# Moving the residual addition of a quantised convolution from GpSimd to VectorE

## The chip, the cores and the metric

The kernel is one program on one core of a Trainium2 chip. The core has TensorE (PE in the profile, PEld for its weight loads), VectorE (DVE), ScalarE (ACT), GpSimd (POOL) and SyncE (SP, which here only issues transfers), and 16 DMA engines that move data between HBM and the on-chip memory. The metric is the device time of one execution in microseconds; the table below gives the median of three.

## The reference, cut to what matters

Four layers follow each other on an input of 32 samples, 16 channels and 256 x 256 pixels. Each normalises its input by groups, convolves it 3 x 3 and adds the result to the input. The change lies in the last layer alone, the quantised one:

```python
def _L3_conv_ref(x, weight_int8, scale_weight, bias):
    n = 2.0 ** (ACTBIT - 1) - 1.0
    x_cl = jnp.transpose(x, (0, 2, 3, 1))
    scale_input = jnp.max(jnp.abs(x_cl)) / 2.0 ** (ACTBIT - 1)
    x_q = jnp.round(jnp.clip(x_cl / scale_input, -n, n))
    ...
    acc = lax.conv_general_dilated(x_q, w_hwio, window_strides=(1, 1), padding=((1, 1), (1, 1)), ...)
    out = acc * (scale_input * scale_weight) + bias
    return jnp.transpose(out, (0, 3, 1, 2))
...
x = x + _L3_conv_ref(_gn(x), L3_conv_weight_int8, L3_conv_scale_weight, L3_conv_bias)
```

## The kernel before

The program runs stage by stage: convolutions 0 and 1, the frequency layer, small stages that work out group parameters and the quantiser's scales, and last `quantised_convolution`, which reads `x3` from HBM and writes the output. A sample is held as 128 partitions (16 channels by 8 rows) by 32 row blocks of 256 pixels. The last stage takes it in **quads** of four row blocks: `NQ` = 8 quads a sample, 256 quads in all, 128 x 1024 elements each (512 KB in f32). The loops are unrolled over `TWO` = 16 quads (two samples).

What happens to a quad k, by engine and line of the kernel before:

- SyncE, L1389: loads it into `xs` (16 slots), 8 quads ahead (`AHEAD_X`).
- ScalarE, L1436 (`scale`): normalises and scales it from `xs` into `xf` (2 slots).
- VectorE, L1475 and L1479: rounds and clips it in two instructions over 1024 elements a partition, the second of which writes bf16 `xq`. L1479 waits for L1475 by a semaphore.
- SyncE, L1398 (`halos`): two transfers of 32 KB each bring the first and last row of each block from `xq` to the halo tile `hq`.
- TensorE, L1496 and L1500: two halves of six matmuls each. The convolution of quad k needs the halos of quads k-1, k and k+1, so it waits for VectorE to have finished quad k+1 and for the halo transfers of that quad.
- ScalarE, L1444 (`output`): brings each half from PSUM to `ys` (4 slots of a quad), scaled, with the bias.
- GpSimd, L1466: adds the input, `ys` = `ys` + `xs`, half a quad (128 x 512) an instruction.
- SyncE, L1405 (`store`): stores the quad from `ys`.

There is no scheduler: each engine runs its list in the order in which the code writes it, and semaphores hold the lists together. The helper `stage` puts work of quad k - lag into step k. So ScalarE's step k is `scale(k)` and then `output(k - 4)` (`LAG` = 4), and SyncE's step k is `halos(k)`, `store(k - 5)` and `load(k + 8)`. VectorE's list before holds the two rounding instructions of a quad and nothing else.

```python
            def step(u, k, first, last):
                stage(scale, u, k, 0, first, TWO)
                stage(output, u, k, LAG, first, TWO)
```

Of the kernel before, what the change touches and what calls it, by code (L numbers as in the profile page):

```python
# [19 lines left out]
T, C, H, W = 32, 16, 256, 256  # L20
# [3 lines left out]
NQ = NB // CB  # L24
# [6 lines left out]
LEVELS = 127.0  # L31
# [7 lines left out]
ROUND = float(1.5 * 2 ** 23)  # L39
# [4 lines left out]
ALU = mybir.AluOpType  # L44
# [97 lines left out]
def hold(engine, sem, value, gate):  # L142

    engine.wait_ge(sem, value)  # L144
    engine.sem_inc(gate, 1)
# [17 lines left out]
def steps(step, lag, n, ends):  # L163


    def body(u, last):
        for k in range(lag, n):
            step(u, k, False, last)
        for k in range(lag):
            step(u if last else u + 1, k + n if last else k, False, last)  # L170
        ends(u)
    for k in range(lag):
        step(0, k, True, False)
    return body


def stage(fn, u, k, lag, first, n):

    if 0 <= k - lag < n:
        fn(u, k - lag)  # L180
    elif k < lag and not first:
        fn(u - 1, k - lag + n)
# [1169 lines left out]
def quantised_convolution(nc, gate, x, y, wq, par, out_scale, out_bias):  # L1352
# [6 lines left out]
    SLOTS, BANKS = 4, 8  # L1359
    TWO = 2 * NQ  # L1360
    XS, LEAD = TWO, 3
    LAG = LEAD + 1
    AHEAD_X = 8
    FREE = 2 * NQ
    POS = NB + 2
    columns = [(slice(1, W), slice(0, W - 1)), (slice(0, W), slice(0, W)), (slice(0, W - 1), slice(1, W))]
    with ExitStack() as ctx:  # L1367
        def sb(n, shape, dt=F32):
            return ctx.enter_context(nc.sbuf_tensor(f"qc_{n}", shape, dt))

        def sem(n):
            return ctx.enter_context(nc.semaphore(f"qc_{n}"))
        xs, ys = sb("xs", [128, XS, CB, W]), sb("ys", [128, SLOTS, CB, W])
        xf = sb("xf", [128, 2, CB, W])
        xq, hq = sb("xq", [128, NQ, CB, W], BF16), sb("hq", [128, 2, POS, W], BF16)
# [4 lines left out]
        scaled, rounded, quant = sem("scaled"), sem("rounded"), sem("quant")  # L1380
        conv_done, evac, added = sem("conv_done"), sem("evac"), sem("added")
# [3 lines left out]
        @block.sync  # L1385
        def _(sp):
            def load(u, k):
                hold(sp, added, (u * TWO + k) * 2 + 2, gate)
                sp.dma_start(xs[:, k], x[u * 2 + k // NQ, :, CB * (k % NQ):CB * (k % NQ) + CB, :]  # L1389
                             ).then_inc(loaded[k], 16)  # L1390

            def halos(u, k):

                e, q = k // NQ, k % NQ
                hold(sp, quant, u * TWO + k + 1 + 2, gate)
                for side in range(2):
                    to = CB * q if side else CB * q + 2
                    sp.dma_start(hq[16 * side:16 * side + 16, e, to:to + CB].rearrange("p b w -> p (b w)"),  # L1398
                                 xq[slice(0 if side else R - 1, 128, R), q].rearrange("p b w -> p (b w)")
                                 ).then_inc(halo_done[q], 16)  # L1400

            def store(u, k):
                q = k % NQ
                hold(sp, added, (u * TWO + k + 1) * 2 + 2 * XS, gate)
                sp.dma_start(y[u * 2 + k // NQ, :, CB * q:CB * q + CB, :], ys[:, k % SLOTS]  # L1405
                             ).then_inc(stored[k % SLOTS], 16)

            def step(u, k, first, last):
                stage(halos, u, k, 0, first, TWO)
                stage(store, u, k, LAG + 1, first, TWO)  # L1410
                if k + AHEAD_X < TWO:
                    load(u, k + AHEAD_X)
                elif not last:
                    load(u + 1, k + AHEAD_X - TWO)

            for k in range(AHEAD_X):
                load(0, k)
            sp.wait_ge(cleared, 1)
            body = steps(step, LAG + 1, TWO, lambda u: None)
            with sp.Fori(0, T // 2 - 1) as u:  # L1420
                body(u, False)
            body(T // 2 - 1, True)
            for slot in range(SLOTS):
                sp.wait_ge(stored[slot], (T * 2 + 1) * 16)
# [31 lines left out]

        @block.gpsimd
        def _(pool):
            pool.sem_inc(added, 2 * XS)
            nc.gpsimd.memset(hq[:], 0.0).then_inc(cleared, 1)  # L1460
            with pool.Fori(0, T // 2) as u:
                for k in range(TWO):
                    for j in range(2):
                        hold(pool, evac, (u * TWO + k) * 2 + j + 1 + BANKS, gate)
                        to = ys[:, k % SLOTS, 2 * j:2 * j + 2, :]
                        nc.gpsimd.tensor_tensor(to, to, xs[:, k, 2 * j:2 * j + 2, :], ALU.add).then_inc(added, 1)  # L1466

        @block.vector
        def _(dve):
            dve.sem_inc(quant, 2)  # L1470
            with dve.Fori(0, T // 2) as u:  # L1471
                for k in range(TWO):
                    at = u * TWO + k
                    dve.wait_ge(scaled, at + 1)
                    nc.vector.tensor_scalar(xf[:, k % 2], xf[:, k % 2], ROUND, ROUND + LEVELS, ALU.add, ALU.min  # L1475
                                            ).then_inc(rounded, 1)
                    dve.wait_ge(rounded, at + 1)
                    dve.wait_ge(conv_done, (at - NQ) * 2 + 2 + FREE)  # L1478
                    nc.vector.tensor_scalar(xq[:, k % NQ], xf[:, k % 2], ROUND - LEVELS, ROUND, ALU.max, ALU.subtract  # L1479
                                            ).then_inc(quant, 1)  # L1480

        @block.tensor
        def _(pe):
# [102 lines left out]
```

## Time and profile before

| | |
|---|---|
| time, median of 3 runs | 7124.9 us (7122.92 to 7131.94) |
| the profiled execution | 7120.41 us, span 7118.6 us |
| last stage, from its first load to the end of the span | 6233.17 to 7118.6 us, 885 us |
| TensorE, VectorE, ScalarE, GpSimd busy, share of the span | 89%, 75%, 50%, 33% |

The shares are means over stages that differ. The last stage, an eighth of the span, is read apart; its steady part goes from about 6300 us to 7078 us, where the last load is issued, and behind that the pipeline drains.

### The profile page before, as it was taken

What the parts mean: (1) busy time and instruction counts of PE and PEld (TensorE: products, weight loads), DVE (VectorE), ACT (ScalarE), POOL (GpSimd) and SP (SyncE); (2) the same over time, 40 slices, a digit from 0 to 9 for tenths busy, and PEclk for the clock granted to TensorE, in tenths of its full rate; (3) what the DMA queues carried; (4) which work ended last, traced back from release to release, by engine and by line L of the source; (5) the groups of instructions that cost most, each with busy time, mean ns of one, the idle gap of its engine ahead of it and who ended that gap; (6) DMA issues with size and microseconds to landing.
All of it is one profiled execution on the core that took longest, in us unless ns stands there. A gap on an engine that the chain in (4) does not pass through costs nothing. (4 is left out here: it accounts for less than half of the span.)

```text
span 7118.6 us, 184044 instructions
## 1 busy us (share of the span) xinstructions
PE 6303.2 (89%) x64176; PEld 4153.2 (58%) x64240; DVE 5306.7 (75%) x7952; ACT 3570.5 (50%) x5017; POOL 2372.5 (33%) x2204
## 2 busy tenths in 40 slices
PE   5899899996999999999269999999999999878887
PEld 2334343443666666666158888888888888723333
DVE  4777777774555555555678888888888888889998
ACT  6777777753333333333023333333333333367777
POOL 2000000001000000000145554555455555389999
PEclk9999999998999999999679999999999999989999
DMA  4666666654555555555058878878877888789998
GB/s 164 206 213 208 205 211 212 203 175 157 183 183 183 183 179 184 182 183 177 25 115 162 156 159 156 160 157 159 159 158 160 159 157 163 137 299 331 332 333 308
DMA packets 1011200, 1341.65 MB, mean 188 GB/s; under 512 B 652460, under 2 KB 657582, under 8 KB 1010478
## 3 DMA queue, kind: packets, MB, share of 16 engines
q1 hardware_dynamic: 861230, 897.17, 50.0%
q10 hardware_dynamic: 149504, 437.14, 18.1%
q8 instruction: 431, 7.06, 0.4%
q14 instruction: 35, 0.29, 0.0%
HBM read 542.88 MB, written 536.87 MB: 152 GB/s over the span
## 5 line engine op out<-in xcount | busy, mean ns | idle before, releaser
L479 PE MATMUL c_ps<-c_xp,c_wt 128*128 128x512 f16 (+1 forms) x9216 | 2176.5, 381 | 133.0 <-DMA c_hp<-c_xp 74.7
L479 PEld LDWEIGHTS c_ps<-c_xp,c_wt 128*128 128x128 f16 x9216 | 899.6, 101 | 1124.2 <-issue 97.9
L701 DVE SCALAR_TENSOR_TENSOR c_ys<-c_ps,c_xs 128x512 f32<-128x512 f32 x1024 | 684.5, 687 | 769.8 <-PE c_ps L485 769.5
L1033 PE MATMUL fl_pm<-mix,fl_z 128*128 128x128 f16 (+1 forms) x24576 | 1160.3, 208 | 0.0
L1033 PEld LDWEIGHTS fl_pm<-mix,fl_z 128*128 128x128 f16 x24576 | 1105.4, 99 | 57.4 <-issue 15.0
L1183 POOL TENSOR_TENSOR fl_sd<-fl_xn 128x256 f32<-128x256 f32 x1024 | 724.3, 729 | 1001.5 <-DVE fl_xn L1217 1001.1
L681 DVE TENSOR_TENSOR c_xp<-c_xf,c_xp 128x1024 f16<-128x1024 f32 x512 | 623.9, 1219 | 404.5 <-ACT c_xp L562 358.9
L1466 POOL TENSOR_TENSOR qc_ys<-qc_ys,qc_xs 128x512 f32<-128x512 f32 x512 | 852.0, 1702 | 15.3 <-ACT qc_ys L1444 15.2
L485 PE MATMUL c_ps<-c_hp,c_wt 96*128 96x512 f16 (+1 forms) x3072 | 835.5, 380 | 0.0
L1048 PE MATMUL fl_pi<-fl_idft,fl_yt 128*128 128x256 f16 x6144 | 813.6, 273 | 0.0
L561 ACT ACTIVATE c_xf<-c_xs,par 128x1024 f32<-128x1024 f32 x256 | 318.0, 1242 | 887.1 <-DVE c_ys L701 585.6
L1120 ACT ACTIVATE fl_yt<-fl_pm 128x512 f16<-128x512 f32 x512 | 305.5, 597 | 788.6 <-PE fl_pm L1033 788.6
L1189 POOL TENSOR_TENSOR fl_xp<-fl_sd,fl_xp 128x512 f16<-128x512 f32 x512 | 594.2, 1161 | 277.9 <-ACT fl_xp L1108 271.7
L906 POOL TENSOR_TENSOR mix<-fw_total,mix 128x1536 f32 x16 | 51.7, 3229 | 1902.2 <-ACT mix L897 1902.2
L707 DVE BATCH_NORM_STATS2 c_stats<-c_ys 128x6 f32<-128x512 f32 x1024 | 653.4, 680 | 0.0
L1048 PEld LDWEIGHTS fl_pi<-fl_idft,fl_yt 128*128 128x128 f16 x6144 | 566.9, 98 | 58.9 <-DVE fl_yt L1222 0.2
L1018 PE MATMUL fl_pd<-fl_dft,fl_xt 128*64 128x129 f16 x12288 | 456.5, 224 | 139.0 <-issue 108.0
L1496 PE MATMUL qc_ps<-qc_xq,base3h 128*128 128x510 bf16 (+1 forms) x1504 | 413.1, 383 | 180.0 <-DMA qc_hq<-qc_xq 146.1
L441 PEld LDWEIGHTS c_psu<-c_rowf,c_ys 128*128 128x128 f32 x4096 | 527.4, 191 | 68.0
L1018 PEld LDWEIGHTS fl_pd<-fl_dft,fl_xt 128*64 128x64 f16 x12288 | 372.9, 111 | 253.3 <-issue 228.8
L485 PEld LDWEIGHTS c_ps<-c_hp,c_wt 96*128 96x128 f16 x3072 | 300.2, 98 | 369.2 <-issue 2.8
L441 PE MATMUL c_psu<-c_rowf,c_ys 128*128 128x48 f32 x4096 | 499.6, 267 | 0.0
(158 smaller groups left out, 8399.5 us busy)
## 6 DMA issues: line engine op xcount, KB each, us to landing
x<-c_ys ACTq DMA_DIRECT2D x512, 512.0 KB, 4.4
c_xs<-in_x SPq DMA_DIRECT2D x256, 512.0 KB, 4.0
c_xs<-x SPq DMA_DIRECT2D x256, 512.0 KB, 4.9
fl_xs<-x SPq DMA_DIRECT2D x1024, 128.0 KB, 3.1
x<-fl_ys ACTq DMA_DIRECT2D x512, 256.0 KB, 3.9
qc_xs<-x SPq DMA_DIRECT2D x256, 512.0 KB, 5.2
out<-qc_ys SPq DMA_DIRECT2D x256, 512.0 KB, 4.3
c_hp<-c_xp SPq DMA_DIRECT2D x1024, 32.5 KB, 2.3
```

The source lines that it names most:

```text
L441: last = nc.tensor.matmul(ps_sum[e][:, 48 * half:48 * half + 48], ys[:, p % SLOTS, 2 * j + b, 128 * half:128 * half + 128], rowf[:, CB * o ...
L479: nc.tensor.matmul(ps[i % BANKS][:, :, to], wt[:, we, w, :], xp[:, d, slot, 2 * j:2 * j + 2, frm], start=s == 1 and n == 0, stop=False)
L485: last = nc.tensor.matmul(ps[i % BANKS][:, :, to], wt[0:96, we, 3 + s, :], hp[0:96, e, at:at + 2, frm], start=False, stop=s == 2)
L681: last = nc.vector.tensor_tensor(xp[:, 1, slot, :, data], xf[:, k % 2], xp[:, 0, slot, :, data], ALU.subtract)
L701: nc.vector.scalar_tensor_tensor(out=out, in0=ps[(2 * k + j) % BANKS][:], scalar=1.0 / (XSCALE * WSCALE), in1=xs[:, x_slot(e, q), 2 * j:2 ...
L707: nc.vector.bn_stats(stats[:, e, 2 * p + j, :], ys[:, slot, 2 * j:2 * j + 2, :]).then_inc(stats_done, 1)
L1018: last = nc.tensor.matmul(ps_d[64 * ri:64 * ri + 64, b, NK * h:NK * h + NK], xt[:, k % 2, d, b, ri, 64 * h:64 * h + 64], dft16[:, w, ri, : ...
L1033: last = nc.tensor.matmul(bank[:, i0:i1, h, :], z[:, k % 2, d, b, h, shift:shift + 128], mix[:, w, g, 64 * c0:64 * c1], start=shift == 1 a ...
L1048: nc.tensor.matmul(to, yt[:, k % 2, d, b, i, :], idft16[:, w, i, :], start=i == 0 and n == 0, stop=False)
L1183: last = nc.gpsimd.tensor_tensor(sd[:, k % 2, :, f], xn[:, k % 2, :, 0:128], xn[:, k % 2, :, 255:127:-1], op)
L1189: nc.gpsimd.tensor_tensor(xp[:, k % 2, 1], sd[:, k % 2], xp[:, k % 2, 0], ALU.subtract).then_inc(x_low, 1)
L1466: nc.gpsimd.tensor_tensor(to, to, xs[:, k, 2 * j:2 * j + 2, :], ALU.add).then_inc(added, 1)
```

## The change

GpSimd's loop of additions is taken out; it keeps only the clearing of `hq`. VectorE gets the addition as one instruction for a whole quad, put into its list behind the rounding of the quad four steps later, at the same lag at which ScalarE brings out the convolution. It adds 2 to the semaphore `added`, as two halves did before. SyncE's, ScalarE's and TensorE's lists stay as they are. VectorE's loop now has four steps ahead of it and a last round behind it, as the lists of the others had.

```diff
         @block.gpsimd
         def _(pool):
-            pool.sem_inc(added, 2 * XS)
             nc.gpsimd.memset(hq[:], 0.0).then_inc(cleared, 1)
-            with pool.Fori(0, T // 2) as u:
-                for k in range(TWO):
-                    for j in range(2):
-                        hold(pool, evac, (u * TWO + k) * 2 + j + 1 + BANKS, gate)
-                        to = ys[:, k % SLOTS, 2 * j:2 * j + 2, :]
-                        nc.gpsimd.tensor_tensor(to, to, xs[:, k, 2 * j:2 * j + 2, :], ALU.add).then_inc(added, 1)
...
+            def add_input(u, k):
+                dve.wait_ge(evac, (u * TWO + k) * 2 + 2 + BANKS)
+                nc.vector.tensor_tensor(ys[:, k % SLOTS], ys[:, k % SLOTS], xs[:, k], ALU.add).then_inc(added, 2)
+
+            def step(u, k, first, last):
+                stage(quantise, u, k, 0, first, TWO)
+                stage(add_input, u, k, LAG, first, TWO)
+
+            body = steps(step, LAG, TWO, lambda u: None)
+            with dve.Fori(0, T // 2 - 1) as u:
+                body(u, False)
+            body(T // 2 - 1, True)
```

VectorE's list inside the loop, before (`ISA` and `REGISTER_ALU` are waits and counters that the sequencer handles, the names are written<-read, and one step is the two TENSOR_SCALAR):

```order
L1475 TENSOR_SCALAR qc_xf<-qc_xf 128x1024
L1478 ISA
L1479 TENSOR_SCALAR qc_xq<-qc_xf 128x1024
L1474 REGISTER_ALU
L1475 TENSOR_SCALAR qc_xf<-qc_xf 128x1024
```

The next quad's rounding follows directly there. The same place in VectorE's list after the change (L1469 and L1473 are the old L1475 and L1479, L1477 is the new wait for `evac`):

```order
L1469 TENSOR_SCALAR qc_xf<-qc_xf 128x1024
L1472 ISA
L1473 TENSOR_SCALAR qc_xq<-qc_xf 128x1024
L1477 ISA
L1478 TENSOR_TENSOR qc_ys<-qc_ys,qc_xs 128x1024
L1468 REGISTER_ALU
L1469 TENSOR_SCALAR qc_xf<-qc_xf 128x1024
```

An instruction of 128 x 1024 elements with two inputs now stands between the rounding of one quad and that of the next, and what is queued behind it is the next rounding.

The beginning of GpSimd's list in the stage, as a difference (L144 is the helper that waits for ScalarE's output):

```order
-L1460 MEMSET qc_hq 128x17408
-L1461 UNCONDITIONAL_BRANCH
-L1461 ISA
-L1466 TENSOR_TENSOR qc_ys<-qc_ys,qc_xs 128x512
-L144 REGISTER_ALU
```

All 512 instructions of L1466 go; the clearing of `hq` comes back under L1459.

## Rows read from the trace of the kernel before

**Rows 1.** The page, busy tenths of two engines in 40 slices of the span

```profile
DVE  4777777774555555555678888888888888889998
...
POOL 2000000001000000000145554555455555389999
```

**Rows 2.** Groups by line, 6300 to 7110 us: busy and mean, then idle before and releaser

```profile
L1466 POOL TENSOR_TENSOR qc_ys<-qc_ys,qc_xs 128x512 f32<-128x512 f32 x484 | 809.2, 1710 | 1.6 <-ACT qc_ys L1444 1.5
L1475 DVE TENSOR_SCALAR qc_xf<-qc_xf 128x1024 f32<-128x1024 f32 x240 | 418.7, 1745 | 1.8 <-ACT qc_xf L1436 1.5
...
L1444 ACT ACTIVATE qc_ys<-qc_ps,out_bias,out_scale 128x512 f32<-128x512 f32 x484 | 374.8, 776 | 168.0 <-PE qc_ps L1500 162.5 <-DMA out<-qc_ys 1.7
L1479 DVE TENSOR_SCALAR qc_xq<-qc_xf 128x1024 bf16<-128x1024 f32 x240 | 369.8, 1541 | 33.8 <-DVE qc_xf L1475 4.5
L1436 ACT ACTIVATE qc_xf<-qc_xs,par 128x1024 f32<-128x1024 f32 x239 | 294.3, 1231 | 2.2 <-DVE qc_xq L1479 1.2
```

**Rows 3.** Timeline at the stage's start: start, duration, engine, line

```profile
6249.38 0.69 DVE L1475 TENSOR_SCALAR qc_xf<-qc_xf 128x1024 f32<-128x1024 f32 x1
...
6250.22 0.69 DVE L1479 TENSOR_SCALAR qc_xq<-qc_xf 128x1024 bf16<-128x1024 f32 x1 [0.15 <-DVE qc_xf L1475]
...
6259.16 1.26 POOL L1466 TENSOR_TENSOR qc_ys<-qc_ys,qc_xs 128x512 f32<-128x512 f32 x1 [11.09 <-ACT qc_ys L1444]
```

**Rows 4.** Groups by line, whole span, VectorE: a two-input instruction in convolutions 0 and 1

```profile
L681 DVE TENSOR_TENSOR c_xp<-c_xf,c_xp 128x1024 f16<-128x1024 f32 x512 | 623.9, 1219 | 404.5 <-ACT c_xp L562 358.9 <-ACT c_xp L564 36.4 <-issue 9.2
```

**Rows 5.** Chain that ended last, 6605 to 6626 us: start, duration, what

```profile
6604.56 1.76 DVE qc_xf L1475
...
6606.44 1.55 DVE qc_xq L1479
...
6608.62 4.38 DMA qc_hq<-qc_xq
...
6613.24 0.82 PE qc_ps L1496 x3
...
6616.72 1.24 ACT qc_xf L1436
...
6617.98 1.76 DVE qc_xf L1475
```

**Rows 6.** Waits, 6300 to 7110 us: total us, times, longest

```profile
ACT qc_ys L1444 <- PE qc_ps L1500: 162.5, 328, 1.8
PE qc_ps L1496 <- DMA qc_hq<-qc_xq: 117.1, 165, 2.0
...
DVE qc_xf L1475 <- ACT qc_xf L1436: 1.5, 2, 1.4
```

**Rows 7.** Transfers, 6310 to 7050 us: queue's MB and share of 16 engines; us to landing

```profile
q1 hardware_dynamic: 77557, 245.58, 96.3%
...
out<-qc_ys SPq DMA_DIRECT2D x221, 512.0 KB, 4.3
...
qc_hq<-qc_xq SPq DMA_DIRECT2D x441, 32.0 KB, 3.8
```

**Rows 8.** Transfers, 6235.5 to 6243.5 us, when only loads run

```profile
DMA packets 765, 2.79 MB, mean 349 GB/s; under 512 B 83, under 2 KB 83, under 8 KB 765
...
q1 hardware_dynamic: 765, 2.79, 100.3%
```

**Rows 9.** Transfers, 500 to 1000 us (convolution 0)

```profile
DMA packets 40558, 105.34 MB, mean 211 GB/s; under 512 B 10801, under 2 KB 10801, under 8 KB 40558
...
q1 hardware_dynamic: 22972, 55.51, 39.3%
q10 hardware_dynamic: 17586, 49.83, 26.1%
```

**Rows 10.** Transfers, 7078 to 7118.6 us, where the stage drains

```profile
q1 hardware_dynamic: 2960, 9.24, 58.4%
...
qc_hq<-qc_xq SPq DMA_DIRECT2D x18, 32.0 KB, 2.0
qc_xs<-x SPq DMA_DIRECT2D x1, 512.0 KB, 5.4
```

More of the change, by code:

```diff
@@ L1470, in _, with quantise @@
             dve.sem_inc(quant, 2)
[L1471 to L1480, printed above, removed]
+            dve.sem_inc(added, 2 * XS)
+            def quantise(u, k):
+                at = u * TWO + k
+                dve.wait_ge(scaled, at + 1)
+                nc.vector.tensor_scalar(xf[:, k % 2], xf[:, k % 2], ROUND, ROUND + LEVELS, ALU.add, ALU.min
+                                        ).then_inc(rounded, 1)
+                dve.wait_ge(rounded, at + 1)
+                dve.wait_ge(conv_done, (at - NQ) * 2 + 2 + FREE)
+                nc.vector.tensor_scalar(xq[:, k % NQ], xf[:, k % 2], ROUND - LEVELS, ROUND, ALU.max, ALU.subtract
+                                        ).then_inc(quant, 1)
+            def add_input(u, k):
[8 more added lines that the diff above has]
+            body(T // 2 - 1, True)
         @block.tensor
```

## The prediction

> **What bounds the kernel now.** I began with the slices of the page [rows 1]: only in the last four of them is GpSimd busy nine tenths of the time, and VectorE is at eight or nine there. That is the last stage, the only one that the change touches, so the rest of the span stays and I read this stage alone. The groups by line of its steady part [rows 2] show two engines with no time to spare. GpSimd's additions fill 809.2 of 810 us. VectorE's two rounding instructions fill 418.7 + 369.8 = 788.5 us, and what is left is nearly all the step from L1475 to L1479. ScalarE makes 2 x 0.776 + 1.231 = 2.78 us a quad.
>
> How long a quad takes is read from the chain of waits [rows 5]: the rounding at 6604.56 us is followed by that of the fourth quad behind it at 6617.98 us, so 13.42 us for four, **3.355 us a quad**. VectorE needs 1.745 + 1.541 = 3.29 of them, and GpSimd 2 x 1.71 = 3.42 by its records, which overlap a little. In the waits [rows 6] VectorE waited for ScalarE for 1.5 us in all. So VectorE and GpSimd together set the pace, and they do so by slowing each other. At the stage's start, before GpSimd has anything to add, the same L1475 and L1479 take 0.69 us each [rows 3]; and an addition that begins while VectorE waits takes 1.26 us, against 1.71 later.
>
> The third reading is of the transfers, which are nearly full as well [rows 7]: 96.3% of the 16 engines' time, 245.58 MB in 740 us. Per quad that is 0.963 x 3.355 = **3.23 us** of DMA work for 1.11 MB (a load, a store, two halos). This is the number on which the forecast turns.
>
> **The change part by part.** *Removed:* two additions a quad on GpSimd, which nothing else in the stage needs it for. The clearing of the halo tile stays, and so does the slow start, in which VectorE's first instruction takes ten microseconds beside it.
>
> *VectorE.* Without GpSimd I take L1475 and L1479 from the start of the stage: from the start of one to the end of the other is 6250.22 + 0.69 - 6249.38 = 1.53 us [rows 3]. The new instruction has two f32 inputs of 128 x 1024; the trace has none that writes f32, and the nearest row, with the same inputs and an f16 result, takes 1.22 us [rows 4]. From below it is bounded by the 0.69 us of a one-input instruction of this size, from above by 2 x 1.26 = 2.52 us, what GpSimd needs for the same work undisturbed; I take 1.22, as it is the same operation on the same engine, and leave the upper end out of the range for that reason. VectorE then has 1.53 + 1.22 = 2.75 us a quad, at worst 4.05. At 2.75 it is no longer the bound.
>
> *The loop that goes through four quads.* The rounding of a quad releases its halos, these the convolution of the quad before, that ScalarE's output, behind which ScalarE's list has the scaling of the quad four later, and that its rounding. In [rows 5] this loop took all 13.42 us: from the end of L1479 at 6607.99 us to the end of the halo transfer 0.63 + 4.38 = 5.01, from there to ScalarE's scaling 3.72, scaling to rounding 1.26, and the two roundings 3.43. After the change the roundings take 1.53, so the loop is 7.14 us plus the halo's landing: with 4.38 it closes in 11.5 us, 2.88 us a quad. The new wait stands on VectorE behind the rounding of a quad, for an output that is four steps old; queued behind it is the next rounding, whose scaling ScalarE starts only when that same output is done. So the addition (1.22) and the scaling (1.23) start together and lie beside each other, and I cost the wait at nothing. Without that cover it would cost up to 1.22 us a loop, 0.3 us a quad.
>
> *SyncE.* Its list is the same. The store of quad k - 5 is issued behind the halos of quad k, and VectorE has added quad k - 5 one step earlier, so SyncE does not wait more than now. That store lands 4.3 us after it is issued [rows 7], while its slot is wanted three steps later; nothing late there.
>
> *What is late next.* With VectorE at 2.75, ScalarE at 2.78 and the loop at 2.88, the largest number left is the 3.23 us of DMA work. It is not a number that waiting has stretched: in convolution 0 the engines are busy for 39.3 + 26.1 = 65.4% of the time and move 211 GB/s, 322 GB/s per busy time [rows 9]; here it is 332 / 0.963 = 345; and the loads at the stage's start, alone and at 100.3%, move 349 [rows 8]. At 349 GB/s the 1.11 MB take 3.19 us. If the transfers stay full, the halos land later, and the loop gives room for it: four times 3.25 less 7.14 is 5.9 us, against 4.4 now. So 1.5 us of work more can stand in the queues, and they should hardly run empty. I take 99.4% busy, **3.25 us a quad**, between 3.23 (full) and 3.29 (98%).
>
> A rule speaks against that. The Trainium skill (HBM Reference, Specifications) says that a core that streams alone reaches about 425 GB/s, bounded by its DMA engines. By it the quad's transfers would take 2.6 us, the loop would be the bound at 2.9, and the gain four times mine; no run here shows that rate, and the full engines of the load burst show 349.
>
> *The sum.* Some 13 of 256 quads fill the pipeline, and the last 8 have no more loads beside them, which leaves 235 at 3.355 - 3.25 = 0.105 us: 24.7 us. In the last 8 the DMA is only 58.4% busy [rows 10], halos land in 2.0 us, and ScalarE's 2.78 us becomes the pace; I count 7 x 0.57 = 4 us. Together 28.7 us: 7120.4 - 28.7 = 7091.7 for the profiled execution, which was 4.5 us under the median of the runs. The forecast against the median is **7096 us**, 0.40% less.
>
> **The rivals.**
>
> *A. The transfers are the next bound* (the forecast). With 3.23 to 3.29 us a quad, 235 x (0.125 to 0.065) + 4 is 33 to 19 us: 7092 to 7106. Against it: a mean of 96.3% may already be the most that a sequence with gaps allows (rival C).
>
> *B. The transfers' records shrink.* If the packets wait for each other inside what counts as busy, the DMA has more to give and the loop or ScalarE binds, at 2.9 to 3.15 us: 235 x (0.455 to 0.205) + 4 gives 111 to 52 us, 7014 to 7073. For it: in the drain, with the queues half empty, halos land in 2.0 us instead of 3.8 [rows 7, 10]. Against it: the two rates above, 345 and 349 GB/s at full engines, from a mixed and an unmixed load. The rule of the HBM Reference in the Trainium skill, named above, would make this case the outcome.
>
> *C. Nothing moves.* The transfers are already the second clock of the stage: 117.1 us in which TensorE waits for halos and 162.5 in which ScalarE waits for TensorE [rows 6]. If one of the 16 engines is full while the mean is 96.3%, VectorE gets idle time and the quad stays at 3.33 to 3.355: at most 10 us, 7115 to 7125.
>
> *D. The addition gets into the rounding's way* (slower). If ScalarE's scaling does not lie beside it but ahead of it, the loop is 7.14 + 1.22 = 8.36 us plus the landing. It beats the present 13.42 only while halos land in less than 5.06 us; now it is 4.4, behind a fuller queue perhaps 5.9. At 5.9 it is 3.56 us a quad, 235 x 0.21 - 4, 45 us more: 7170. Against it: the landing grows only with work in the queue, and at 3.56 us a quad the queue would be emptier than now.
>
> **How the numbers follow.** A 0.60, B 0.14, C 0.15, D 0.11. What a measurement of this kernel can tell from no change is about 0.2%, 14 us, so "faster" is below 7111. Faster are A, less 0.01 for its slow edge, and B: 0.73. The same are C and that edge: 0.16. Slower is D: 0.11. The likeliest case alone gives 7088 to 7110, with the spread of the runs. The range leaves out the fast half of B and most of D: 7050 to 7125.
>
> **What would show it.** In the profile after, L1469 and L1473 at 0.69 us each and L1478 near 1.22; VectorE's busy share in the stage down from 97% to about 85%; starts of L1469 3.25 us apart; the DMA share of 6310 to 7050 us at 98% or more, at no more than 350 GB/s; halos landing at 5 to 6 us instead of 3.8; VectorE waiting for ScalarE, and TensorE more for halos than now. It is wrong if the DMA share falls or the rate passes 360 GB/s (B), if VectorE idles at an unchanged pace and 96% (C), or if L1469 follows L1478 without a gap while ScalarE waits for VectorE (D).

## The result and the profile after

The changed kernel takes **7049.1 us**, median of four runs (7040.0 to 7052.0), against 7128.4 us before: a ratio of 0.9885, 95% interval 0.9871 to 0.9900. Timed a second time beside other versions it took 7037.7 us against 7125.6, ratio 0.9878 (0.9862 to 0.9894). It is faster by 1.2%; 0.4% was forecast, and the forecast's 7050 to 7125 us missed the first of these medians by 1 us and the second by 12.

The groups by line of the steady part, 6300 to 7040 us of the kernel after (busy and mean, then idle time before and what ended it), answer to [rows 2]:

```profile
L1444 ACT ACTIVATE qc_ys<-qc_ps,out_bias,out_scale 128x512 f32<-128x512 f32 x492 | 380.6, 774 | 97.4 <-PE qc_ps L1507 94.4
L1478 DVE TENSOR_TENSOR qc_ys<-qc_ys,qc_xs 128x1024 f32<-128x1024 f32 x246 | 301.5, 1226 | 89.0 <-ACT qc_ys L1444 85.4
L1436 ACT ACTIVATE qc_xf<-qc_xs,par 128x1024 f32<-128x1024 f32 x244 | 300.3, 1231 | 1.3
L1473 DVE TENSOR_SCALAR qc_xq<-qc_xf 128x1024 bf16<-128x1024 f32 x244 | 169.4, 694 | 31.9 <-DVE qc_xf L1469 1.7 <-PE qc_ps L1507 0.3
L1469 DVE TENSOR_SCALAR qc_xf<-qc_xf 128x1024 f32<-128x1024 f32 x244 | 167.5, 687 | 0.6
```

The rounding instructions are at 0.69 us, the addition at 1.23, and VectorE now waits for ScalarE for 85 us. It is no longer the bound. The transfers from 6310 to 7000 us answer to [rows 7] (packets, MB, share of 16 engines; then issues, KB, us to landing):

```profile
DMA packets 80451, 254.69 MB, mean 369 GB/s; under 512 B 14631, under 2 KB 14631, under 8 KB 80449
...
q1 hardware_dynamic: 80449, 254.67, 100.1%
...
out<-qc_ys SPq DMA_DIRECT2D x229, 512.0 KB, 4.6
qc_xs<-x SPq DMA_DIRECT2D x228, 512.0 KB, 5.6
qc_hq<-qc_xq SPq DMA_DIRECT2D x457, 32.0 KB, 4.5
```

The engines are full, as forecast, but at 369 GB/s, not 345. At 1.11 MB a quad that is 3.02 us instead of the 3.25 of the forecast. The halos land in 4.5 us instead of 3.8. In the chain of waits, 6600 to 6626 us, the halo transfers now have the largest share, 37.5%, and VectorE's two rounding lines 8.1%; over the stretch of [rows 5] before, the same groups had 20.8% and 41.5%:

```profile
by line: DMA qc_hq<-qc_xq 37.5%; issue 11.7%; PE qc_ps L1503 11.3%; PE qc_ps L1507 10.0%; SPq L1398 9.4%; DVE qc_xq L1473 5.4%; ACT qc_xf L1436 5.2%; ACT qc_ys L1444 3.1%; DVE qc_xf L1469 2.7%; SPq L1389 1.7%; SPq L1405 1.5%; SPq L1420 0.5%
```

Whether the chain waits there for full transfers or only for its own loop, this view does not say; e5 to e11 below ask that.

Where the time came from: the stage took 885.4 us before (6233.17 to 7118.6) and takes 797.6 (from its first load at 6252.04 to 7049.6), 87.8 us less. Of that, 235 quads at 3.355 - 3.02 = 0.335 us are 79 us. From the issue of the last load to the end it takes 34.8 us (from 7014.81) instead of 39.0 (from 7079.65), so 4.2 us come from the drain; the rest, 5 us, is left for the filling. The stage of the repeated profile took 802.0 us, so a difference of a few us in this account lies within the spread. The profiled execution as a whole gained only 69 us, because the stages ahead, which the change doesn't touch, came out 18.9 us longer in it; in the repeated profile of the same kernel the last stage started at 6234.5 us.

### The profile page after: what moved, and what is told of

It is laid out like the page before. It is cut to its first block and busy times, and to the rows that moved or that the text cites. A ratio compares the mean times of both kernels' runs of the same rounds, so it can differ in the third digit from the quotient of the medians.

```text
span 7049.6 us, 183209 instructions
## 1 busy us (share of the span) xinstructions
PE 6326.5 (90%) x64176; PEld 4162.4 (59%) x64240; DVE 5142.0 (73%) x8208; ACT 3558.2 (50%) x5017; POOL 1520.3 (22%) x1692
## 5 line engine op out<-in xcount | busy, mean ns | idle before, releaser
L1183 POOL TENSOR_TENSOR fl_sd<-fl_xn 128x256 f32<-128x256 f32 x1024 | 724.2, 729 | 995.9 <-DVE fl_xn L1217 995.5
L1108 ACT ACTIVATE fl_xp<-fl_sd 128x512 f16<-128x512 f32 x512 | 321.6, 628 | 346.2 <-issue 178.7
L1113 ACT ACTIVATE fl_z<-fl_pd 128x516 f16<-128x516 f32 x512 | 307.9, 601 | 356.4 <-PE fl_pd L1018 342.7
```

Source lines behind the costliest of these rows:

```text
L1183: last = nc.gpsimd.tensor_tensor(sd[:, k % 2, :, f], xn[:, k % 2, :, 0:128], xn[:, k % 2, :, 255:127:-1], op)
```

## The experiments

The forecast's sum rested on 3.23 us of DMA work a quad, which turned out to be 3.02. Two theories for that: GpSimd's additions slow the transfers, so that taking them out speeds these up; or the recorded busy time of a transfer is itself stretched while the queues are shallow, and GpSimd has no part in it. A second question came from the first answers: are the full transfers really the bound now, or the loop through four quads, or SyncE, which has four issues a quad to make? Each kernel below ran once, under the profiler; the kernel after and the one with halved additions ran again, each in four timed executions. The kernel before, run once beside each group of single runs, took 7120.0 to 7128.6 us. "Small" says that an instruction works on 32 of the 256 columns and the rest of the quantised tile stays zero, so e1, e3, e4, e5, e9 and e11 leave out part of the rounding (e5, e9 and e11 of the scaling too); e11 also leaves out half of the stores, and e6 three quarters of the halos. Pace is 500 us divided by the loads issued between 6400 and 6900 us, good to 0.02 us; the DMA share adds up the time that the packets took and can pass 100%; GB/s per share is the rate divided by it. The edits are cut to the lines that matter.

| run | us | pace, us a quad | DMA share | GB/s | GB/s per share | halos land, us |
|---|---|---|---|---|---|---|
| before | 7120.4 | 3.36 | 96.3% | 332 | 345 | 3.7 |
| after | 7051.4 | 3.03 | 100.1% | 369 | 369 | 4.5 |
| e1, before, small rounding | 7036.9 | 3.01 | 100.1% | 370 | 370 | 4.5 |
| e2, after, slow VectorE | 7080.5 | 3.18 | 98.4% | 351 | 357 | 4.0 |
| e3, after, small rounding | 7025.3 | 2.98 | 100.4% | 373 | 372 | 4.5 |
| e4, e3 and idle additions | 7202.4 | 3.65 | 87.8% | 305 | 347 | 2.5 |
| e5, small scaling and rounding | 7017.5 | 2.99 | 100.4% | 372 | 371 | 4.5 |
| e6, quarter halos | 7022.3 | 2.98 | 98.6% | 356 | 361 | 4.3 |
| e7, loads by GpSimd | 7073.0 | 3.11 | 100.4% | 359 | 358 | 4.4 |
| e8, after, slower VectorE | 7118.3 | 3.36 | 96.1% | 332 | 345 | 3.8 |
| e9, e5, stores by ScalarE | 7018.0 | 2.94 | 100.8% | 378 | 375 | 4.8 |
| e11, e5, half stores | 6973.9 | 2.75 | 93.8% | 310 | 330 | 3.8 |
| e12, halos by GpSimd | 7128.4 | 3.31 | 94.6% | 336 | 355 | 4.4 |
| e13, halved additions | 7017.7 | 3.01 | 100.2% | 370 | 369 | 4.5 |
| a1, after, again | 7038.3 | 3.01 | 100.2% | 368 | 367 | 4.5 |
| e14, e13 again | 7037.0 | 3.01 | 100.1% | 369 | 369 | 4.5 |

**e1: the kernel before, with VectorE relieved**

```diff
-  nc.vector.tensor_scalar(xf[:, k % 2], xf[:, k % 2], ROUND, ...)
+  nc.vector.tensor_scalar(xf[:, k % 2, :, 0:32], xf[:, k % 2, :, 0:32], ROUND, ...)
-  nc.vector.tensor_scalar(xq[:, k % NQ], xf[:, k % 2], ROUND - LEVELS, ...)
+  nc.vector.tensor_scalar(xq[:, k % NQ, :, 0:32], xf[:, k % 2, :, 0:32], ROUND - LEVELS, ...)
```

> The kernel before, but VectorE rounds only 32 of 256 columns of each row block (the rest of the quantised tile stays zero), so VectorE cannot be the bound and GpSimd still adds. Theory 1 (GpSimd's additions slow the transfers): the transfers fill up at their old rate per busy time, 345 GB/s, 3.2 us a quad, the stage about 850 us. Theory 2 (the records' busy time stretches when the queues are shallow, and GpSimd has no part in it): 369 GB/s at 100%, 3.02 us a quad, the stage about 800 us. If GpSimd itself is the bound, 2.6 to 3.4 us a quad with the transfers below 100%.

GpSimd's group and the transfers of this run, 6400 to 6900 us:

```profile
L1467 POOL TENSOR_TENSOR qc_ys<-qc_ys,qc_xs 128x512 f32<-128x512 f32 x332 | 417.6, 1272 | 82.4 <-ACT qc_ys L1445 80.8
```

```profile
q1 hardware_dynamic: 58426, 184.96, 100.1%
...
qc_hq<-qc_xq SPq DMA_DIRECT2D x332, 32.0 KB, 4.5
```

GpSimd makes all its additions, at 1.27 us instead of 1.71, and the transfers run at 370 GB/s. Theory 1 falls here. The time is as good as that of the kernel after: what held the kernel before was VectorE's rounding and GpSimd's additions together, neither alone.

**e2 and e8: the kernel after, with VectorE made slow and GpSimd idle**

```diff
   nc.vector.tensor_tensor(ys[:, k % SLOTS], ys[:, k % SLOTS], xs[:, k], ALU.add).then_inc(added, 2)
+  nc.vector.tensor_scalar(pa[:, k % 2], pb[:], 1.0, 2.0, ALU.add, ALU.min).then_inc(spare, 1)
+  dve.wait_ge(spare, u * TWO + k + 1)
```

Here `pb` has 1024 elements a partition (e2) or 1376 (e8).

> The kernel after, with one more VectorE instruction of 128x1024 a quad on a tile that nothing else uses; GpSimd idle. VectorE becomes the bound at about 3.25 us a quad. Theory 1: the transfers keep 3.02 us of busy time a quad, so their share falls to 93% and the rate per busy time stays at 369 GB/s. Theory 2: the share stays at 96% or more and the rate per busy time falls towards 345 GB/s.

> The kernel after with an extra VectorE instruction of 128x1376 a quad on a tile of its own, GpSimd idle: the pace of the kernel before, 3.3 to 3.4 us a quad, without its additions on GpSimd. If the busy time of the records follows the pace alone: share 96%, about 345 GB/s per busy time, halos landing at 3.8 us, as in the kernel before. If GpSimd had a part in it: share 90%, 369 GB/s per busy time.

The transfers of e2, then of e8, 6400 to 6900 us:

```profile
q1 hardware_dynamic: 55403, 175.40, 98.4%
...
qc_hq<-qc_xq SPq DMA_DIRECT2D x315, 32.0 KB, 4.0
```

```profile
q1 hardware_dynamic: 52422, 165.95, 96.1%
...
qc_hq<-qc_xq SPq DMA_DIRECT2D x298, 32.0 KB, 3.8
```

This settles that GpSimd has no part in it. At the pace of the kernel before, with no GpSimd at all, e8 has that kernel's share, rate and landing time to the last digit or next to it, and its time within 0.15% (7118.3 us against 7128.6 beside it). The share read there was no measure of how much work the engines had left: in e8 each quad has 0.961 x 3.36 = 3.23 us of busy time, in e2 3.13, in the kernel after 3.03, for the same transfers. Why the recorded time of a packet grows as the pace falls, no trace here shows.

**e3 and e4: GpSimd's additions beside the work, not in it**

```diff
+  hold(pool, evac, (u * TWO + k) * 2 + j + 1 + BANKS, gate)
+  nc.gpsimd.tensor_tensor(pa[:, j], pb[:, j], pb[:, 1 - j], ALU.add).then_inc(spare, 1)
+  pool.wait_ge(spare, (u * TWO + k) * 2 + j + 1)
```

e3 is the kernel after with e1's edit; e4 has these lines on top.

> The kernel after with the rounding on 32 of 256 columns (the rest of the quantised tile stays zero). Control for the other two: both theories expect the transfers full at 369 GB/s, 3.02 us a quad. A higher rate would say that VectorE's rounding slows the transfers too.

> The run before this one, plus GpSimd additions as in the kernel before (two of 128x512 a quad, released by the same output), but on two tiles of their own that nothing else reads. Theory 1: the transfers stay full but at 345 GB/s, 3.2 us a quad. Theory 2: 369 GB/s, 3.02 us a quad, as without them.

e3 came out as expected, within 1% (373 GB/s, 2.98 us a quad). VectorE's groups in e4, 6400 to 6900 us:

```profile
L1490 DVE TENSOR_TENSOR qc_ys<-qc_ys,qc_xs 128x1024 f32<-128x1024 f32 x138 | 277.4, 2010 | 0.4 <-ACT qc_ys L1446 0.3
...
L1485 DVE TENSOR_SCALAR qc_xq<-qc_xf 128x128 bf16<-128x128 f32 x137 | 141.1, 1030 | 18.4 <-DVE qc_xf L1481 0.9
L1481 DVE TENSOR_SCALAR qc_xf<-qc_xf 128x128 f32<-128x128 f32 x138 | 85.5, 620 | 0.0
```

Neither theory named this outcome. GpSimd touches tiles that nothing else reads, and still VectorE's addition goes from 1.23 to 2.01 us and the two small roundings from 0.22 and 0.23 to 0.62 and 1.03, while GpSimd's additions go from 1.27 (e1) to 1.44. VectorE is the bound at 3.65 us a quad, and the transfers, which now have gaps, are at 347 GB/s per share, near the 345 of e8. So e4 doesn't tell the theories apart, but shows that the two engines slow each other without sharing data. How, the timeline of e4 shows (start, duration, engine, line):

```profile
6598.94 1.27 POOL L1468 TENSOR_TENSOR qc_pa<-qc_pb 128x512 f32<-128x512 f32 x1
6598.97 2.32 DVE L1490 TENSOR_TENSOR qc_ys<-qc_ys,qc_xs 128x1024 f32<-128x1024 f32 x1
```

VectorE's addition begins 0.03 us behind GpSimd's and ends 1.08 us after that one's end at 6600.21, so it waited for it and then ran nearly its usual 1.23. The Trainium skill (SBUF — State Buffer, SBUF: two separate sides) says that VectorE and GpSimd share one port pair, which a GpSimd instruction, or a VectorE instruction in a two-port mode or with two inputs in SBUF (the on-chip memory), holds as an exclusive lock for its whole length, and that engines and DMA cannot contend. The runs agree with both: with the wait above, and with transfers at 370 GB/s beside GpSimd's additions (e1) and 369 without them. The undisturbed records of the kernel before, 2 x 0.69 + 2 x 1.27 = 3.92 us, exceed its 3.355 us a quad, which would speak against a whole lock; but part of a record does not grow with the work. A rounding takes 0.22 us for 128 elements and 0.69 for 1024, and a GpSimd instruction with two inputs 0.73 us for 256 (L1183, in the frequency layer) and 1.27 for 512. Without the fixed parts of some 0.15 and 0.19 us, two of each come to 3.2 us, an estimate from these records, and that fits into 3.355.

**e5, e9 and e11: what binds when the engines are relieved**

```diff
 # e5, on top of e3
-  nc.scalar.activation(xf[:, k % 2], xs[:, k], ACT.Identity, ...)
+  nc.scalar.activation(xf[:, k % 2, :, 0:32], xs[:, k, :, 0:32], ACT.Identity, ...)
 # e9, on top of e5: store() goes from SyncE's steps to the end of ScalarE's
+  stage(store, u, k, LAG + 1, first, TWO)
 # e11, on top of e5
-  sp.dma_start(y[..., CB * q:CB * q + CB, :], ys[:, k % SLOTS])
+  sp.dma_start(y[..., CB * q:CB * q + 2, :], ys[:, k % SLOTS, 0:2])
```

> The kernel after with ScalarE's scaling and VectorE's rounding on 32 of 256 columns (the rest of the quantised tile stays zero). ScalarE falls to about 1.9 us a quad, VectorE to 1.9; TensorE's 2.6 us is the next number of an engine. Theory 1 (full transfers are the bound after the change): still 2.98 to 3.02 us a quad at 370 to 375 GB/s. Theory 2 (the loop or ScalarE is the bound and the transfers only look full): 2.6 to 2.8 us a quad, 400 GB/s or more.

> The run with scaling and rounding on 32 of 256 columns, and the stores issued by ScalarE's queue instead of SyncE's. There SyncE never waited: either its four issues a quad are the bound, or the full queues hold its issues up. Theory 1 (transfers full): still 2.95 to 3.05 us a quad, 370 GB/s, with SyncE's issues taking longer or waiting for VectorE. Theory 2 (SyncE's list is the bound): 2.6 to 2.75 us a quad, where TensorE's 2.6 binds, 400 GB/s or more.

> The run with scaling and rounding on 32 of 256 columns, with stores of two of four row blocks (256 KB instead of 512 KB; half of the output isn't written). SyncE's list is the same. Theory 1 (transfers full): the quad falls to 2.6 to 2.8 us. Theory 2 (SyncE's list is the bound): 2.95 to 3.0 us a quad, with the transfers at 290 GB/s and well under 100%.

With ScalarE and VectorE relieved, e5 keeps its 2.99 us, so neither engine nor the loop is the bound. But in e5 SyncE never waited for VectorE, so its list could have been. In e9, without the stores in its list, it waits (waits of SyncE's queue, 6400 to 6900 us):

```profile
SPq L145 <- DVE qc_xq L1476: 83.4, 87, 2.2
```

and the pace only goes from 2.99 to 2.94, close to what full transfers were to give and far from the 2.6 to 2.75 of the other theory. In e11 the smaller stores take it to 2.75, and there SyncE's own list shows (timeline of its queue):

```profile
6601.03 0.35 SPq L1390 DMA_DIRECT2D qc_xs<-x  x1
6601.56 1.14 SPq L1399 DMA_DIRECT2D qc_hq<-qc_xq  x2
6603.05 0.36 SPq L1406 DMA_DIRECT2D out<-qc_ys  x1
6603.77 0.35 SPq L1390 DMA_DIRECT2D qc_xs<-x  x1
```

Load to load it is 2.74 us when nothing holds it; in e5 the issue of two halos takes 1.29 to 1.67 us instead of 1.14. So the full transfers are the bound after the change, and SyncE's list the next, a quarter of a microsecond below.

**e6: smaller halos**

```diff
-  sp.dma_start(hq[16 * side:16 * side + 16, e, to:to + CB]..., xq[..., q]...)
+  sp.dma_start(hq[16 * side:16 * side + 16, e, to:to + 1]..., xq[..., q, 0:1]...)
```

> The kernel after, but each halo transfer brings one of the four row blocks (8 KB instead of 32 KB; the rest of the halo tile stays zero). Theory 1: the quad has less DMA work and becomes faster, 2.85 to 2.95 us a quad, until ScalarE's 2.78 us binds; the share stays at 98% or more. Theory 2: the halos land sooner, the loop closes sooner, also under 3.0 us, but with the share of the transfers falling below 97%.

A miss for both: 48 KB fewer a quad, and the pace goes only from 3.03 to 2.98. The 1.05 MB of loads and stores move at 352 GB/s here, at 351 in e5 and 357 in e9. That points to the loads and stores as what is full, not the engines by bytes of every kind. It is not shown: the smaller halos come in as many packets as before (58877 for 168 loads against 58308 for 165), and with the share at 98.6% and no engine relieved, another bound isn't excluded in e6. Whether the memory or the engines' handling of the transfers sets the figure isn't settled either.

**e7 and e12: other queues, as candidates**

```diff
 # e7: load() goes to GpSimd, one step behind the rounding
+  pool.wait_ge(quant, u * TWO + k + 1 + 2)
+  pool.dma_start(xs[:, k], x[...]).then_inc(loaded[k], 16)
 # e12: halos() goes to GpSimd
+  pool.dma_start(hq[16 * side:16 * side + 16, e, to:to + CB]..., xq[...]).then_inc(halo_done[q], 16)
```

> The kernel after with the loads issued by GpSimd's queue, so that halos and stores do not stand behind them in one queue; a candidate that may beat both. If the transfers are the bound: within 1% of 3.02 us a quad, halos landing sooner than 4.5 us. If the landing of the halos is the bound: 2.85 to 2.9 us a quad.

> The kernel after with the halo transfers issued by GpSimd's queue, which is idle; SyncE keeps two issues a quad. A candidate that may beat both. Theory 1 (transfers full): 3.0 to 3.1 us a quad, no gain. Theory 2 (SyncE's list): 2.85 to 2.9 us a quad, about 30 us less.

Both are slower than the kernel after. With two queues e7 moves 359 GB/s at full engines, its stores land in 6.1 us, and ScalarE waits for them. e12 has the waits of GpSimd's and VectorE's side (6400 to 6900 us, total, times, longest):

```profile
POOL qc_hq L1456 <- DVE qc_xq L1476: 318.0, 144, 6.1
DVE qc_ys L1481 <- ACT qc_ys L1432: 104.3, 69, 4.4
ACT qc_ys L1432 <- PE qc_ps L1510: 101.7, 121, 3.0
```

The steps come in bursts with waits of up to 6 us, and the pace is 3.31. Why was not followed up.

**e13, and both kernels timed again**

```diff
-  nc.vector.tensor_tensor(ys[:, k % SLOTS], ys[:, k % SLOTS], xs[:, k], ALU.add).then_inc(added, 2)
+  to = ys[:, k % SLOTS, 2 * j:2 * j + 2, :]     # for each half j, behind its own wait
+  nc.vector.tensor_tensor(to, to, xs[:, k, 2 * j:2 * j + 2, :], ALU.add).then_inc(added, 1)
```

> The kernel after with the addition in two VectorE instructions of 128x512, each released by its half of ScalarE's output, as GpSimd had them. VectorE has about 2.9 us a quad instead of 2.75. All theories: within 0.05 us of 3.02 us a quad, since VectorE stays below the bound; so that the gain is that of the engine, not of the one instruction a quad.

> The kernel after once more, timed against the kernel before. The last stage again 795 to 800 us, 3.02 us a quad. If the late start of the stage was a draw of that execution: stage start at 6220 to 6240 us and a time of 7020 to 7040 us; if it belongs to the kernel: start at 6250 us and 7045 to 7055 us.

> The version with two additions of 128x512 a quad on VectorE, timed. The stage 795 us, as in the kernel after. If its 7018 us was a draw: within 0.2% of the kernel after timed beside it. If it is the better version: 15 to 30 us less.

The pace is that of the kernel after. The 7017.7 us of its first run were a draw: in that profile the last stage started at 6220.3 us and took 795.6; in e14's it started at 6237.6 and took 797.6. Over four executions, e14 takes 7035.5 us against 7037.7 of the kernel after, ratios to before of 0.9876 (0.9859 to 0.9893) and 0.9878. The gain belongs to the engine, not to the one instruction a quad, and no version that does all the work beats the kernel after by what can be measured.

## Why the prediction was wrong

- *What bounds the kernel now:* right. VectorE and GpSimd set the pace by slowing each other: relieving VectorE (e1) or emptying GpSimd (after) gives the same pace.
- *VectorE's costs:* right. 0.687 + 0.694 + 1.226 us against 0.69, 0.69 and 1.22.
- *The wait costs nothing:* right in effect. VectorE does wait for the output, 85.4 us in the steady part, and the rounding starts straight behind the addition (0.6 us of idle in 244); but e13, where it waits for the scaling instead, has the same pace.
- *The transfers are next and fill up:* right, with two signs off: 100.1%, the halos landing later, at 4.5 us where 5 to 6 were expected, and TensorE waiting less for them, not more: 46.5 us in 740, against 117.1 in 810 [rows 6].
- **The step that failed** is the term of 3.23 us of DMA work a quad, with the sentence that "it is not a number that waiting has stretched". It was stretched: 3.03 us at full queues. By the prediction's own sign, a rate above 360 GB/s, this was wrong at 369. 235 quads times the missing 0.23 us (3.25 forecast, 3.02 measured) are 54 of the 59 us by which the stage's gain was missed (28.7 forecast, 87.8 measured); the other 5 are left for the filling. The support for it was read too quickly. The rate of convolution 0 [rows 9] comes from queues that also run with gaps and another mix, so its agreement meant little. The burst of loads [rows 8] was not full throughout. In slices of 0.2 us it has a gap in its first half (busy tenths, then GB/s):

```profile
DMA  9999999999464789988998998999999999999999
GB/s 410 451 369 410 430 430 410 410 389 287 184 164 164 266 287 287 287 266 287 348 307 328 348 369 328 328 307 348 410 410 328 369 389 348 369 430 451 410 389 471
```

The nine slices ahead of the gap move 412 GB/s on average, so the 349 is a mean with the gap in it, and the row itself spoke against 345 to 349 as the rate of full engines. The same stretch of the kernel after, with a smaller gap, moves 386:

```profile
DMA packets 848, 3.09 MB, mean 386 GB/s; under 512 B 94, under 2 KB 94, under 8 KB 848
...
q1 hardware_dynamic: 848, 3.09, 99.8%
```

- *The drain:* right, 4.2 us against 4.
- *The rivals:* B, with 0.14, had the size (2.9 to 3.15 us) and that the records shrink, and the wrong bound: no engine and no loop took over. The 425 GB/s of the Trainium skill (HBM Reference, Specifications) was not reached in the steady part of any run; full transfers moved 359 to 378 GB/s there. C and D did not come.

## What to carry to other kernels

A DMA share just under 100% is not the share of the work done: at the same transfers it stood at 96% while 11% more rate was left (369 against 332 GB/s). Before it is taken as a floor, slow the consumer a little or relieve it, and see whether rate per share moves with the pace. And an addition moved from GpSimd to VectorE can make VectorE faster, if the two were waiting for each other: here three instructions took 2.6 us where two had taken 3.3.

## What the runs showed of the hardware

- Busy time of the same transfers a quad: 3.03 us at full queues, 3.13 at a pace of 3.18 us, 3.23 at 3.36, 3.2 at 3.65.
- VectorE and GpSimd slow each other on tiles that they don't share: 1.23 to 2.01 us for VectorE's addition, 0.23 to 1.03 for a rounding of 128 elements a partition (e4 against e3). A VectorE addition begun 0.03 us behind a GpSimd one ends 1.08 us after it.
- Loads and stores together, 1.05 MB a quad, stopped at 347 to 357 GB/s when SyncE and ScalarE issued them and the DMA share was 98.6% or more, with halos of 64 KB or 16 KB a quad (after, e5, e6, e9).
- Two transfers of 32 KB take SyncE 1.14 us to issue, and up to 1.67 when the queues are full (e11, e5).
- The stages ahead, of the same code in every run, ended between 6220 and 6252 us in the profiles: a spread of 32 us that a single time of a change in the last stage carries with it.
